# Six later groups of dummy TensorE products left out at the start of an eight-core graph kernel, pair 0's incidence moved to the front of VectorE

## Chip, cores and metric

One Trainium2 chip, all 8 cores (two dies of four). Each core works on a batch of 16 graphs of its own and the cores never speak to each other. The metric is device microseconds of the slowest core, from the start of the launch to its end. For this kernel a difference under about 0.2% (0.45 us) can't be told from no change.

## What is computed

128 graphs of 128 nodes and 256 features go through four graph blocks, each added to its input and followed by a layer norm. `adj` is a 128x128 weighted adjacency, the same in all four:

```python
x = _layernorm(x + _L0_gnn_ref(x, adj, ...))   # three GCN layers: adj @ (x W) + b, relu between
x = _layernorm(x + _L1_gnn_ref(x, adj, ...))   # hypergraph convolution, 256 -> 512 -> 256
x = _layernorm(x + _L2_gnn_ref(x, adj, ...))   # q, k, v; softmax over nodes of row sums; w * v
x = _layernorm(x + _L3_gnn_ref(x, adj, ...))   # exp of leaky_relu, normalised; three hops
```

In the second block the incidence is `H = (adj != 0)`, each hyperedge has the size `H.sum(axis=1)`, and `H B^-1 H^T` is the 128x128 matrix that the kernel calls k.

## The kernel before

A core's 16 graphs are 8 pairs, and every step works on one pair (256 columns). The five engines run in parallel, each through a list of its own. The lists come from the tables `PE_PLAN`, `ACT_PLAN`, `DVE_PLAN`, `POOL_PLAN` and `SP_PLAN`: a step has one number for each pair, `in_order` sorts all of an engine's steps by that number, and the engine issues them in that order. The numbers are nothing but sort keys. No engine waits for a time; it waits on semaphores for the steps that it reads from. Of `"k": (8.94, 12.42, ...)` the first number places pair 0's k, the second pair 1's.

Products of inputs in float32 (`ax`, `k`) stand in the trace as two records each. The weight products split both sides into a high and a low part and use three fp32r products (`mm3`, lines 591 to 593, of 256 columns each).

The first steps on the data, for pair 0, are these:

- SP issues the loads: adjT of pair 0, x_in of pair 0, adjT of pair 1, w2, x_in of pairs 1 and 2, adjT of pair 2, w3 and so on. ACT issues w1.
- DVE: `setup_w1` makes the low part of w1 (L1057), `incidence` writes incT and the hyperedge sizes (L1157, two instructions and their accumulator reads), `edge_inv` is its reciprocal (L1163).
- POOL: `inc_w` (L1420) and `weight` (L1414) make incT_w.
- PE: `k` (L712, two products), which waits for both of POOL's; `ax` (L654, four products), which waits for adjT and x_in; then `h1` (twelve products), which waits for w1's low part and for axT's, which ACT (L855) and DVE (L1116) make of ax's bank in two halves for pair 0. Then pair 1's k, pairs 1 and 2's ax, and pair 0's s2, the first row `w_hi,h1T_hi`.

Ahead of all that PE issues products of the identity with itself, whose result nobody reads. Nine single ones stand at the start (`WARM_UP`, L842). Further ones stand in the list as steps `setup_fill0` to `setup_fill5`, each of which takes the next PSUM bank and issues `FILL = 3` products:

```python
def fill(name):

    bank = take(name, None)
    for _ in range(FILL):
        mm(bank[:, 0:P], ident[:], ident[:], start=True, stop=True)
```

`take` hands out the eight banks in turn and waits until the step that had the bank eight turns before has been read; a bank that a fill had is free at once.

Of the kernel before, what the change touches and what calls it, by code (L numbers as in the profile page):

```python
# [22 lines left out]
CORES = 8  # L23
WARM_UP = 9
FILL = 3
FILLS = 6
P = 128
G = 2
EPS = 1e-5
# [3 lines left out]


PE_PLAN = {
    "setup_fill5": 4.53,
    "setup_fill3": 5.76,
    "setup_fill4": 7.00,
    "setup_fill1": 7.64,
    "setup_fill2": 8.29,  # L40
    "k": (8.94, 12.42, 22.15, 33.98, 70.96, 82.17, 102.65, 108.98),
    "ax": (9.38, 12.85, 13.72, 17.61, 35.12, 38.26, 48.30, 56.52),
    "setup_fill0": 10.24,
    "h1": (11.01, 15.99, 19.34, 26.47, 39.12, 43.71, 55.11, 69.56),
    "s2": (14.58, 20.74, 24.85, 32.58, 45.11, 52.30, 75.85, 82.61),
    "deg": (17.39, 26.26, 47.38, 64.10, 81.09, 94.06, 113.12, 119.03),
# [66 lines left out]
}  # L113
DVE_PLAN = {
    "setup_w1": 4.98,
    "incidence": (5.58, 8.41, 15.65, 16.00, 30.30, 41.29, 77.68, 99.91),
    "edge_inv": (5.98, 8.81, 16.28, 22.77, 39.01, 52.77, 84.24, 100.31),
    "ax_lo": (10.46, 14.68, 18.23, 24.02, 36.83, 42.63, 51.58, 61.35),
    "setup_w2": 11.43,
    "h1_lo": (13.30, 19.71, 23.02, 29.70, 43.23, 50.30, 64.92, 78.48),  # L120
# [1424 lines left out]
```

## Time and profile before

| | |
|---|---|
| median of 3 runs | 224.62 us (224.52 to 224.63) |
| the profiled execution's own time | 224.44 us |
| its span, slowest core (cores 1 and 6) | 222.6 us |
| spans of all cores | 221.3 to 222.6 us |
| PE busy in the span | 213.2 us (96%) |
| DVE, ACT, POOL busy | 76%, 71%, 57% |
| chain of work that ended last | PE 92%, POOL 3%, issue 2%, DVE 1% |

How to read it: the profile is of one execution, and its page is of core 1, one of the two slowest. Times within it run from the span's start. The execution's own time is 1.84 us longer than the span, which is what lies around it. A busy PE isn't a PE at its full rate: busy is the time in which at least one product is in flight, so a product that takes twice as long at a lower clock counts as busy too. Records of products overlap, so the spacing of their starts, not their length, is what one costs in a row of them.

### The profile page before, as it was taken

Reading aid. Unit: us, or ns where it says so; the run is one execution under the profiler, and the core shown is the slowest. Engines: PE = TensorE matmul, PEld = TensorE weight load, DVE = VectorE, ACT = ScalarE, POOL = GpSimd, SP = SyncE. Lnnn points to the kernel's source line nnn. Section 1 sums busy time; section 2 is a strip of 40 time slices with the busy share of each in tenths; the row PEclk is TensorE's granted clock in tenths of the full one; section 3 lists DMA queues with packets and bytes.
Section 4 is the critical chain, followed back from the end, with each engine's and each line's share of the span. In section 5 each row is a group of like instructions: output and inputs, shape, how many; then the busy total and the mean of one; then the engine's idle time right before and its main releaser. Section 6 shows DMA issues by size and latency. Waiting matters only on the chain.

```text
span 222.6 us, 5344 instructions; the slowest of 8 cores (221.3 to 222.6 us)
## 1 busy us (share of the span) xinstructions
PE 213.2 (96%) x1656; PEld 207.4 (93%) x1656; DVE 170.0 (76%) x531; ACT 157.8 (71%) x374; POOL 127.6 (57%) x236
## 2 busy tenths in 40 slices
PE   7999999999999999999999999999999999999960
PEld 7999979999998999999999999999999999999940
DVE  0255664888687979597888986889979879987884
ACT  3077866899897479795688827888847778877740
POOL 1201473979999759893657548482375335346063
PEclk9999999999999999999999999999999999999996
DMA  5989451301000000000000000000000100201112
GB/s 137 284 251 187 160 141 41 82 3 49 3 0 0 4 1 3 0 0 3 1 0 4 0 0 4 1 0 3 0 3 1 47 4 0 94 6 47 47 50 95
DMA packets 9407, 9.79 MB, mean 44 GB/s; under 512 B 1442, under 2 KB 8100, under 8 KB 9380
## 3 DMA queue, kind: packets, MB, share of 16 engines
q1 hardware_dynamic: 9092, 9.18, 14.7%
q8 instruction: 14, 0.23, 0.4%
q10 hardware_dynamic: 288, 0.27, 0.4%
q14 instruction: 13, 0.11, 0.2%
HBM read 7.35 MB, written 2.10 MB: 42 GB/s over the span
## 4 chain that ended last, share of the span: by engine, by line
PE 92%; POOL 3%; issue 2%; DVE 1%; ACT 0%; POOLq 0%
PE bank L591 20%; PE bank L593 20%; PE bank L592 20%; PE bank L606 6%; PE bank L753 3%; PE bank L654 3%; PE bank L599 3%; PE bank L822 3%; PE bank L828 3%; PE bank L585 2%; PE bank L842 2%; PE bank L712 2%; PE bank L771 1%; PE bank L629 1%; PE bank L805 1%
## 5 line engine op out<-in xcount | busy, mean ns | idle before, releaser
L888 ACT ACTIVATE x<-x,ln_shift,ln_rstd 128x256 f32<-128x256 f32 x48 | 26.1, 595 | 4.2 <-POOL ln_shift L1433 4.2
L1429 POOL TENSOR_TENSOR ln_rstd<-ln_var_eps,neg_half 128x2 f32<-128x2 f32 x31 | 23.7, 765 | 2.6 <-POOL ln_var_eps L1426 0.2
L1426 POOL TENSOR_SCALAR ln_var_eps<-ln_mean_var 128x2 f32<-128x2 f32 x31 | 7.9, 256 | 22.9 <-DVE ln_mean_var L1101 21.6
L960 ACT ACTIVATE h_act<-bank,hyp_b_col 128x256 f32<-128x256 f32 x32 | 13.4, 470 | 9.3 <-PE bank L593 5.8
L591 PE MATMUL bank<-w_hop_hi,x3T_hi 128*128 128x256 f32 x64 | 19.1, 299 | 0.0
L591 PE MATMUL bank<-w2c_hi,hT_hi 128*128 128x258 f32 x64 | 19.1, 298 | 0.0
L591 PE MATMUL bank<-kxT_hi,hyp_w1T_hi 128*128 128x256 f32 x64 | 18.6, 290 | 0.0
L592 PE MATMUL bank<-w2c_lo,hT_hi 128*128 128x258 f32 x64 | 18.1, 283 | 0.0
L593 PE MATMUL bank<-w2c_hi,hT_lo 128*128 128x258 f32 x64 | 18.1, 283 | 0.0
L593 PE MATMUL bank<-w_hop_hi,x3T_lo 128*128 128x256 f32 x64 | 18.0, 281 | 0.0
L592 PE MATMUL bank<-w_hop_lo,x3T_hi 128*128 128x256 f32 x64 | 18.0, 281 | 0.0
L592 PE MATMUL bank<-kxT_lo,hyp_w1T_hi 128*128 128x256 f32 x64 | 17.9, 279 | 0.0
L593 PE MATMUL bank<-kxT_hi,hyp_w1T_lo 128*128 128x256 f32 x64 | 17.9, 279 | 0.0
L1095 DVE BATCH_NORM_STATS2 ln_stats<-x 128x6 f32<-128x256 f32 x48 | 17.7, 412 | 0.0
L1462 POOL TENSOR_TENSOR alphaT<-e_exp,adjT 128x256 f32<-128x256 f32 x8 | 6.0, 749 | 20.0 <-ACT e_exp L1026 20.0
L1109 DVE TENSOR_TENSOR hT_lo<-h_act,hT_hi 128x512 fp32r<-128x512 f32 x16 | 13.2, 828 | 2.8 <-ACT hT_hi L855 2.8
L1420 POOL TENSOR_TENSOR incT_w<-incT,edge_inv 128x256 f32<-128x256 f32 x8 | 5.3, 667 | 14.7 <-DVE edge_inv L1163 14.6
L1407 POOL TENSOR_TENSOR adjT_parts_lo<-adjT,adjT_parts_hi 128x256 fp32r<-128x256 f32 x8 | 7.8, 981 | 8.2 <-ACT adjT_parts_hi L855 8.2
L592 PEld LDWEIGHTS bank<-w2c_lo,hT_hi 128*128 128x128 f32 x64 | 12.2, 190 | 0.0
L593 PEld LDWEIGHTS bank<-w2c_hi,hT_lo 128*128 128x128 f32 x64 | 12.2, 190 | 0.0
L592 PEld LDWEIGHTS bank<-w_hop_lo,x3T_hi 128*128 128x128 f32 x64 | 12.1, 189 | 0.1
L1402 POOL TENSOR_TENSOR x<-x_in,b_b_rows 128x512 f32<-128x512 f32 x8 | 11.5, 1454 | 1.0 <-PE bank L606 0.7
(191 smaller groups left out, 865.7 us busy)
## 6 DMA issues: line engine op xcount, KB each, us to landing
x_in<-in_x SPq DMA_DIRECT2D x8, 256.0 KB, 5.0
out<-y SPq DMA_DIRECT2D x7, 256.0 KB, 2.2
adjT<-in_adjT SPq DMA_DIRECT2D x8, 128.0 KB, 6.2
qkv<-in_w_hop SPq DMA_DIRECT2D x2, 384.0 KB, 8.5
x<-in_w SPq DMA_DIRECT2D x2, 256.0 KB, 6.8
h_act<-in_hyp_w1T SPq DMA_DIRECT2D x1, 512.0 KB, 8.3
y_pair<-in_hyp_w2T SPq DMA_DIRECT2D x1, 512.0 KB, 9.1
w_qkv_raw<-in_w_qkv SPq DMA_DIRECT2D x1, 384.0 KB, 7.8
```

What stands on the lines that cost most here:

```text
L591: mm(dst, lhsT[0], rhs[0], start=start, stop=False)
L592: mm(dst, lhsT[0], rhs[1], start=False, stop=False)
L593: return mm(dst, lhsT[1], rhs[0], start=False, stop=stop)
L606: last = mm(dst[:, at:at + N], src[:, g, c * P:(c + 1) * P], mix[:, g, 0:N], start=True, stop=True)
L888: nc.scalar.activation(buf[p][:, g, :], buf[p][:, g, :], ACT.Identity, bias=shift[n][p][:, g:g + 1], scale=rstd[n][p][:, g:g + 1]).then_in ...
L960: last = nc.scalar.activation(h_act[p][:, h, :], bank_of(f"widen{half}", p)[:, i * G * N:(i + 1) * G * N], ACT.Relu, bias=hyp_b1_col[:, h: ...
L1095: v.bn_stats(stats[n][p][:, g, :], src).then_inc(stated[n].sem, 1)
L1109: v.tensor_tensor(dst, src, hi.bitcast(F32), ALU.subtract).then_inc(done.sem, 1 if done.per == 1 or done is hT_lo else 2)
L1402: gp.tensor_tensor(x1[p][:], x_in[p][:], both(b3_row), ALU.add).then_inc(x_b3_made.sem, 1)
L1407: gp.tensor_tensor(flat(adjT_parts[p][1]), flat(adjTs[p]), flat(adjT_parts[p][0]).bitcast(F32), ALU.subtract).then_inc(adjT_lo.sem, 1)
L1426: gp.tensor_scalar(var_eps[n][p][:], mean_var[n][p][:, :, 1], EPS, None, ALU.add).then_inc(averaged[n].sem, 1)
L1429: gp.tensor_tensor(rstd[n][p][:], var_eps[n][p][:], neg_half[:], ALU.pow).then_inc(rooted[n].sem, 1)
```

## The change

Six groups of three dummy products are taken out of PE's list: five stood ahead of pair 0's k, one between pair 0's ax and h1. The nine single ones stay. On DVE, incidence and edge_inv of pair 0 now stand ahead of `setup_w1`, and those of pair 1 stand behind pair 0's `ax_lo`. Nothing real is added or left out.

```diff
-FILLS = 6
 PE_PLAN = {
-    "setup_fill5": 4.53,
-    "setup_fill3": 5.76,
-    "setup_fill4": 7.00,
-    "setup_fill1": 7.64,
-    "setup_fill2": 8.29,
-    "k": (8.94, 12.42, 22.15, 33.98, 70.96, 82.17, 102.65, 108.98),
-    "ax": (9.38, 12.85, 13.72, 17.61, 35.12, 38.26, 48.30, 56.52),
-    "setup_fill0": 10.24,
+    "k": (5.50, 12.42, 22.15, 33.98, 70.96, 82.17, 102.65, 108.98),
+    "ax": (5.60, 12.85, 13.72, 17.61, 35.12, 38.26, 48.30, 56.52),
 DVE_PLAN = {
     "setup_w1": 4.98,
-    "incidence": (5.58, 8.41, 15.65, 16.00, 30.30, 41.29, 77.68, 99.91),
-    "edge_inv": (5.98, 8.81, 16.28, 22.77, 39.01, 52.77, 84.24, 100.31),
+    "incidence": (4.88, 10.51, 15.65, 16.00, 30.30, 41.29, 77.68, 99.91),
+    "edge_inv": (4.93, 10.56, 16.28, 22.77, 39.01, 52.77, 84.24, 100.31),
```

PE's list at its start, before (in brackets what an instruction waits for; x8 are eight alike; line numbers after the change are 7 lower, as lines went out ahead of them):

```order
L842 MATMUL bank<-ident 128x128 [waits consts_set]
L842 MATMUL bank<-ident 128x128 x8
L585 MATMUL bank<-ident 128x128 x15
L712 MATMUL bank<-incT_w,incT 128x129 [waits weight_set,inc_w_made]
L712 MATMUL bank<-incT_w,incT 128x129
L654 MATMUL bank<-adjT,x_in 128x128 [waits x_loaded0,adj_loaded0]
L654 MATMUL bank<-adjT,x_in 128x128 x3
L585 MATMUL bank<-ident 128x128 x3
L591 MATMUL bank<-axT_hi,w_hi 128x256 [waits ax_lo,weights_lo_dve]
```

And the same place after:

```order
L835 MATMUL bank<-ident 128x128 [waits consts_set]
L835 MATMUL bank<-ident 128x128 x8
L705 MATMUL bank<-incT_w,incT 128x129 [waits weight_set,inc_w_made]
L705 MATMUL bank<-incT_w,incT 128x129
L647 MATMUL bank<-adjT,x_in 128x128 [waits x_loaded0,adj_loaded0]
L647 MATMUL bank<-adjT,x_in 128x128 x3
L584 MATMUL bank<-axT_hi,w_hi 128x256 [waits ax_lo,weights_lo_dve]
```

The rest of PE's list has the same order. As the fills took banks, three later steps near the start wait for another bank's reader: pair 2's ax no longer for `k_sb`, pair 0's s2 for `k_sb` in place of `ax_lo`, the first degree row for `ax_lo` too.

DVE's list at its start, before:

```order
L1057 TENSOR_TENSOR w_lo<-x,w_hi 128x512 [waits weights_hi]
L1157 TENSOR_SCALAR incT,edge_size<-adjT 128x128 [waits adj_loaded0]
L1157 TENSOR_SCALAR incT,edge_size<-adjT 128x128
L1163 RECIPROCAL edge_inv<-edge_size 128x2 [waits inc_made]
L1157 TENSOR_SCALAR incT,edge_size<-adjT 128x128 [waits adj_loaded1]
L1157 TENSOR_SCALAR incT,edge_size<-adjT 128x128
L1163 RECIPROCAL edge_inv<-edge_size 128x2 [waits inc_made]
L1116 TENSOR_TENSOR axT_lo<-bank,axT_hi 128x256 [waits ax_hi] x2
L1057 TENSOR_TENSOR w_lo<-x,w_hi 128x512 [waits weights_hi]
```

And after:

```order
L1150 TENSOR_SCALAR incT,edge_size<-adjT 128x128 [waits adj_loaded0]
L1150 TENSOR_SCALAR incT,edge_size<-adjT 128x128
L1156 RECIPROCAL edge_inv<-edge_size 128x2 [waits inc_made]
L1050 TENSOR_TENSOR w_lo<-x,w_hi 128x512 [waits weights_hi]
L1109 TENSOR_TENSOR axT_lo<-bank,axT_hi 128x256 [waits ax_hi] x2
L1150 TENSOR_SCALAR incT,edge_size<-adjT 128x128 [waits adj_loaded1]
L1150 TENSOR_SCALAR incT,edge_size<-adjT 128x128
L1156 RECIPROCAL edge_inv<-edge_size 128x2 [waits inc_made]
L1050 TENSOR_TENSOR w_lo<-x,w_hi 128x512 [waits weights_hi]
```

Pair 0's incidence has changed places with w1's low part, and pair 1's has gone behind pair 0's axT_lo. ACT, POOL and SP have the lists that they had.

## Rows read from the trace of the kernel before

**Rows 1.** Spans of the cores and their mean granted TensorE clock.

```profile
core 0: 221.3 us, clock 0.989
core 1: 222.6 us, clock 0.992
...
core 4: 221.3 us, clock 0.988
...
core 6: 222.6 us, clock 0.992
core 7: 222.2 us, clock 0.991
```

**Rows 2.** Core 1, PE by stretch: us, busy and records, granted clock, DMA share, GB/s.

```profile
20.00:60.00 40.00, 40.00 (x337) 1.00 0.29 83
60.00:140.00 80.00, 79.61 (x636) 1.00 0.01 2
140.00:212.00 72.00, 72.00 (x538) 1.00 0.06 20
```

**Rows 3.** Core 1, PE in order of time: start us, us from first to last, what, [idle].

```profile
1.52 4.21 PE L842 MATMUL bank<-ident 128*128 128x128 f32 x18 [1.52 <-POOL neg_half L1366]
5.52 4.44 PE L585 MATMUL bank<-ident 128*128 128x128 f32 x30
9.80 0.61 PE L712 MATMUL bank<-incT_w,incT 128*128 128x129 f32 x4
10.25 1.06 PE L654 MATMUL bank<-adjT,x_in 128*128 128x128 f32 x8
11.14 0.83 PE L585 MATMUL bank<-ident 128*128 128x128 f32 x6
11.88 0.37 PE L591 MATMUL bank<-axT_hi,w_hi 128*128 128x256 f32 x1
...
13.39 0.61 PE L712 MATMUL bank<-incT_w,incT 128*128 128x129 f32 x4
13.84 1.95 PE L654 MATMUL bank<-adjT,x_in 128*128 128x128 f32 x16
15.54 0.36 PE L591 MATMUL bank<-w_hi,h1T_hi 128*128 128x256 f32 x1
```

**Rows 4.** Line 842 on core 1: duration ns min/median/max, first and last start.

```profile
L842 PE MATMUL bank<-ident x18: 421/421/581, 1.5 to 5.3; 128*128 128x128 f32 x18
```

**Rows 5.** Core 1, PE by single microseconds, columns as in rows 2.

```profile
6.00:7.00 1.00, 1.00 (x6) 1.00 0.74 242
7.00:8.00 1.00, 1.00 (x9) 1.00 1.08 335
8.00:9.00 1.00, 1.00 (x11) 1.00 0.99 283
```

**Rows 6.** Core 4, the same view at its start and at its end.

```profile
4.00:5.00 1.00, 1.00 (x9) 1.00 0.83 220
5.00:6.00 1.00, 1.00 (x12) 1.00 0.91 260
...
212.60:216.20 3.60, 1.14 (x5) 1.00 0.21 73
216.00:217.00 1.00, 0.00 (x0) 0.60 0.28 96
```

**Rows 7.** Core 4, PE in order of time: pair 0's first s2 product.

```profile
14.15 0.36 PE L591 MATMUL bank<-w_hi,h1T_hi 128*128 128x256 f32 x1
```

**Rows 8.** Core 1, issues on SP in order of time.

```profile
0.73 0.43 SPq L515 DMA_DIRECT2D adjT<-in_adjT  x1
1.22 0.45 SPq L512 DMA_DIRECT2D x_in<-in_x  x1
```

**Rows 9.** Median us to landing of the issues in three narrow windows (0.5:1.19, 1.23:1.6, 3.22:3.3).

```profile
adjT<-in_adjT SPq DMA_DIRECT2D x1, 128.0 KB, 4.1
x_in<-in_x SPq DMA_DIRECT2D x1, 256.0 KB, 6.0
x_in<-in_x SPq DMA_DIRECT2D x1, 256.0 KB, 7.3
```

**Rows 10.** Core 1, DVE in order of time.

```profile
5.29 0.69 DVE L1057 TENSOR_TENSOR w_lo<-x,w_hi 128x512 fp32r<-128x512 f32 x1 [5.29 <-ACT w_hi L855]
5.90 0.28 DVE L1157 TENSOR_SCALAR_CACHE_REDUCE incT<-adjT 128x128 f32<-128x128 f32 x1
...
11.31 0.87 DVE L1116 TENSOR_TENSOR axT_lo<-bank,axT_hi 128x256 fp32r<-128x256 f32 x2 [3.00 <-ACT axT_hi L855]
```

**Rows 11.** Core 1, POOL in order of time.

```profile
7.29 0.19 POOL L1414 COPY incT_w<-adjT 128x2 f32<-128x2 f32 x1
```

## The prediction

> **What bounds the kernel now.** I read the spans of the cores first [rows 1]: they differ by 1.3 us, cores 1 and 6 are last with 222.6, cores 0 and 4 first with 221.3. Then PE by long stretches on core 1 [rows 2]: from 20 to 212 us it is busy 191.6 of 192 us. So PE's list is the bound, and what comes to PE earlier at the start should come out earlier at the end. Then PE in order of time [rows 3], where the reader is to see that the first 11.9 us hold only 1.34 us of real work: the dummies from 1.52 to 9.80, k and ax from 9.80 to 11.14, three dummies more. The issues and landings [rows 8, 9] show what that work waited for: adjT of pair 0 landed at 0.73 + 4.1 = 4.83, x_in of pair 0 at 1.22 + 6.0 = 7.2. Both were there long before 9.80. The groups of fills hold real work back.
>
> Then PE's clock. The view's granted clock reads 1.00 from the span's start, but the products say otherwise. The first 18 records on core 1 last 421 ns [rows 4]; from 4.21 us less 0.42 for the last one and 0.16 for the longer first one, over 17 starts, one costs 0.213 us [rows 3, 4]. The 8 records of pair 0's ax cost 0.89 us, 0.111 each [rows 3]. These are the two levels, 1.2 and 2.4 GHz. The records per microsecond show the rise: 6, then 9, then 11 on core 1, so at about 7.4 [rows 5]; on core 4 already 9 from 4.0 to 5.0 and 12 in the next, so at about 4.6 [rows 6]. All cores had worked on unbroken from 1.52: the rise came 3.1 us after that on core 4 and 5.9 us after it on core 1. The same instructions are done at 14.15 on core 4 and at 15.54 on core 1 [rows 3, 7], 1.39 us apart, and the spans are 1.3 us apart [rows 1]. That is this trace's own experiment on what an earlier start is worth: all of it reaches the end. **It also says that the slowest core is the one whose clock rises last**, and that's the core I sum for.
>
> **The fills ahead of k: what they free.** My mark is the first product of pair 0's s2, 15.54 on core 1 [rows 3]. Work behind it is the same before and after.
>
> - DVE can start incidence at 4.83 in place of 5.90. From there to the end of POOL's copy it took 7.48 - 5.90 = 1.58 us [rows 10, 11]. k can start at 6.4. The nine dummies end at about 5.5, so PE idles 0.9 us.
> - At the lower clock k's 4 records cost 0.85, to 7.25; x_in is there (7.2); ax's 8 cost 1.70, to 8.95. ax thus starts 3.0 us earlier than before.
> - From the middle of ax (10.25 + 0.45 = 10.70) to h1's first product (11.88) passed 1.18 us, the hand-over through ACT and DVE, which PE's clock doesn't touch. After: middle at 8.1, h1 at 9.28. The three dummies that filled this place are gone; they cost nothing then, since PE had to wait anyway, and PE now stands idle 0.33 us there.
> - h1 cost 13.39 - 11.88 = 1.51 us at the upper clock. At the lower I estimate 0.213 / 0.111 = 1.9 times that, 2.9 at most; 256 columns at half the clock would be nearer 2.6, and I use 2.6: to 11.9.
> - Pair 1's k: 0.45 at the upper clock, 0.85 at the lower. Pairs 1 and 2's ax: 1.70 and 3.4. The last load that they need, x_in of pair 2, landed at 3.20 + 7.3 = 10.5 [rows 9], ahead of both.
>
> All at the lower clock, the mark comes at 11.9 + 0.85 + 3.4 = 16.15: 0.6 us later than before. All at the upper clock: k to 6.85, ax from 7.2 (x_in), h1 at 7.2 + 0.45 + 1.18 = 8.83 to 10.34, then k of pair 1 not before 10.7 (below), the mark at 10.7 + 0.45 + 1.70 = 12.85: 2.7 us earlier. **The change is worth -2.7 to +0.6 us, and the clock alone decides where.** For a rise at T between 9.3 and 16.15 the work left at T shrinks by 0.46 of itself, so the mark is at 16.15 - 0.46 (16.15 - T). It breaks even with 15.54 at T = 14.8.
>
> **When does it rise?** This the trace doesn't show, since before nothing broke the work. Bounds: if a break of 0.33 us doesn't count, PE works on from 6.4, and 3.1 to 5.9 us later is 9.5 to 12.3; if it does, it works on from 9.28, and that gives 12.4 to 15.2. With eight cores the slowest is near the upper end of either, 12.3 or 15.2, for marks at 14.4 (-1.1 us) and 15.7 (+0.15). A break of 0.33 in 5.5 us of work is small, and I take a value in between but nearer the first, T = 13.2: mark 14.8, so -0.7 us.
>
> **DVE's move.** For pair 0 it is in the sum: without it DVE would reach incidence at 5.90, and k would start 1.07 us later. w1's low part, 0.69 us [rows 10], now stands behind it and is done near 6.2, while h1 comes at 9.28; 3 us cover it. Pair 1's incidence goes behind axT_lo. axT_lo ended 1.04 us after ax (12.18 against 11.14) [rows 3, 10], so it will end at 10.0 at the lower clock, and with 1.58 more pair 1's incT_w is there at 11.6, just ahead of PE, which gets to it at 11.9. At the upper clock: 7.2 + 1.93 + 1.58 = 10.7 against 10.34, a wait of 0.37 us, in the sum above. Behind it on DVE stands w2's low part, needed at the mark, some 3 us off. PE's changed bank waits all look at readers that ran over 2 us earlier. I cost them at nothing.
>
> The engines behind follow, as they are driven by data, and the weights' later loads had room: cores 0 and 4 are 1.3 us ahead with the same loads. Beyond these 1.3 us it is an assumption, which only the low end of my range uses.
>
> **Sum.** The profiled execution took 224.44 us, 222.6 of it the span; less 0.7 it would be 223.7. The median of the runs is 0.18 above that execution, so the forecast is 224.62 - 0.7 = 223.9 us.
>
> **Rivals.**
>
> *The clock falls back on the cores where it rose early.* At the end of core 4, with 1.14 us of product time in the 3.6 us from 212.6, the granted clock fell at about 216.2, the clock being 0.60 on average in the microsecond from 216 [rows 6]. After the change an early core does k and ax, 1.34 us, in the 3.6 us from 5.1 to 8.7: hardly more. It would then do h1 at the lower clock and rise again 3.1 to 5.9 us after some 8.9. By the sum above its mark is then at 14.3 to 15.5. So no core has kept the early lead, and the slowest is at -0.1 to -0.5: 224.1 to 224.5, mostly no change. The short gap speaks against it: 1.3 us with no product at all, not the 2 us and more of the end.
> The Trainium skill, "TensorE: Matmul & The Clock Gate", section "HAM oscillation", tells of this as a rule: a kernel whose bursts of products are parted by waits for transfers drops to half rate in the wait and begins each burst cold. By that rule the time is this rival's or the next one's; the end of core 4 agrees with it, and no run here has yet shown it at a start.
>
> *The clock rises too late on the slowest core* (the other side). The 0.9 us before k and the 0.33 before h1 may both undo what the work before them had gained towards a rise, and then T can be beyond 14.8. At T = 16.15 or a little more the mark is 0.6 to 0.7 us late: 225.3. It decides from T = 14.8 on. For it: the low clock on core 1 outlasted 5.5 us of unbroken work. Against: h1, k and ax are 6.9 us of such work at the lower clock, longer than any core needed before.
>
> *The gain is there and is lost later*, to ACT or a load: 224.6. Against it stand rows 1 with rows 3 and 7, as told.
>
> **How the numbers follow.** Forecast's mechanism (clock up by 13.8, mark at least 0.45 us earlier, 222.3 to 224.15): 0.55, its likeliest value 223.9. Clock falls back or rises at 13.8 to 15.8, or the gain is lost: 0.26, nearly all within 0.2%. Rises later still, or one of these with a late load: 0.19, 225.1 to 225.6. The range: the low end is T = 11 (16.15 - 2.4 = 13.8, or -1.75), rounded to 223.0; the high end, 225.1, leaves out only the tail of the slower rival.
>
> **What would show it.** Right: k at about 6.4 and ax at 7.2 to 7.3 on core 1; records of 421 ns or so in h1 on the late cores and 11 records a microsecond from 13 us at the latest; the mark at about 14.8 on the slowest core; span 221.9. Wrong: k's product waiting beyond 6.8; on cores 0 and 4 records of the long kind in h1 (the clock fell back); long ones in s2 on any core (rise after 14.8); PE waiting for pair 1's k by over 0.5 us; or the spans not following the marks.

## The result and the profile after

| | before | after |
|---|---|---|
| median | 224.53 us (20 runs, 224.15 to 224.69) | 224.09 us (20 runs, 223.45 to 224.71) |
| ratio after / before, 95% interval | | 0.9985 (0.9978 to 0.9992) |
| the profiled execution | 224.44 us, span 222.6 | 224.36 us, span 222.6 |
| busy in the span: PE, DVE, ACT, POOL | 96%, 76%, 71%, 57% | 95%, 76%, 71%, 58% |

The kernel is faster by 0.15%, which is 0.3 to 0.4 us, with an interval that leaves zero out. That is half of the forecast 0.7 us, on its side and inside its range. Among the prediction's classes the result stands between two. The time lies in the first one's 222.3 to 224.15 (chance 0.55), and in the trace the clock was up by 13.8 us on every core. But that class also asked for a mark at least 0.45 us earlier, and on the slowest core it came 0.22 us earlier; a gain of 0.15% is what the second class (0.26) calls within 0.2%. Two runs, of 243 and 253 us, in which some cores show a mean clock of 0.88 or less, are left out of all medians, ratios and means in this document.

The median hides more than it shows. The spans of the cores in the profiled execution after (core, us from the first to the last instruction, mean granted TensorE clock; the others lie between 220.7 and 221.4 us):

```profile
core 0: 222.6 us, clock 0.992
...
core 4: 222.0 us, clock 0.980
...
core 6: 220.3 us, clock 0.991
...
```

Against [rows 1] the first core now ends 1.0 us earlier and the last one when it did before. The slowest core is now core 0, but it is another from run to run: before and after, each of the eight was the slowest at least once. Every run lists the spans of its cores, so this can be averaged over runs, for all eight cores, for the slowest and for the fastest of each run. The last column counts the core executions whose mean clock was below 0.9835, a value that no core of before showed (0 of 184 in one set of runs, 0 of 160 in another); core 4 above is one.

| | runs | mean of all cores | slowest | fastest | clock below 0.9835 |
|---|---|---|---|---|---|
| before, first chip | 23 | 221.94 | 222.60 | 221.33 | 0 of 184 |
| before, second chip | 20 | 221.99 | 222.65 | 221.40 | 0 of 160 |
| after | 20 | 221.18 | 222.38 | 220.20 | 12 of 160 |

The two sets of before differ by 0.05 us, which gives an idea of what another chip can add. The average core gained 0.76 us. That it is close to the forecast of 0.7 confirms nothing, since the forecast was for the slowest core, and that one gained 0.22. The kernel's time is that of the slowest of eight, and the spread between fastest and slowest went from 1.3 to 2.2 us. **The gain is there, and by the spans two thirds of it are lost to scatter.**

On the page of the slowest core, the chain that ended last is still mostly PE's, but with 87% in place of 92%. Followed back, it now leaves PE at 13.10 us, where pair 1's k waited for POOL's copy; before, it ran through k, ax and the dummies back to 1.52 us:

```profile
PE 87%; POOL 2%; issue 2%; DVE 1%; ACT 0%; POOLq 0%
```

PE in order of time on core 0, after, from the start to the mark (columns as in [rows 3]; line numbers are 7 lower than before):

```profile
1.52 4.21 PE L835 MATMUL bank<-ident 128*128 128x128 f32 x18 [1.52 <-POOL neg_half L1359]
7.37 1.20 PE L705 MATMUL bank<-incT_w,incT 128*128 128x129 f32 x4 [1.65 <-POOL incT_w L1407]
8.37 1.91 PE L647 MATMUL bank<-adjT,x_in 128*128 128x128 f32 x8
10.45 0.49 PE L584 MATMUL bank<-axT_hi,w_hi 128*128 128x256 f32 x1 [0.17 <-DVE axT_lo L1109]
...
11.97 0.28 PE L586 MATMUL bank<-axT_hi,w_lo 128*128 128x256 f32 x1
13.10 0.68 PE L705 MATMUL bank<-incT_w,incT 128*128 128x129 f32 x4 [0.85 <-POOL incT_w L1407]
13.62 1.95 PE L647 MATMUL bank<-adjT,x_in 128*128 128x128 f32 x16
15.32 0.37 PE L584 MATMUL bank<-w_hi,h1T_hi 128*128 128x256 f32 x1
```

The dummies after the first nine are gone. k (line 705) waited 1.65 us for POOL, and starts at 7.37, 2.4 us before the 9.80 of [rows 3]. k's and ax's products are of the slow kind (ax: 8 records in 1.91 us). The first record of h1 lasts 0.49 us and the others 0.28: the clock rose within it, at about 10.7. Then PE waits 0.85 us for pair 1's incT_w. The mark is at 15.32; core 1 of before had 15.54. Pair 1's and 2's ax take the same 1.95 us as in [rows 3], so the changed bank waits cost nothing there.

The same places on core 6, the first to end:

```profile
6.53 0.68 PE L705 MATMUL bank<-incT_w,incT 128*128 128x129 f32 x4 [1.16 <-POOL incT_w L1407]
7.09 1.13 PE L647 MATMUL bank<-adjT,x_in 128*128 128x128 f32 x8
8.80 0.36 PE L584 MATMUL bank<-axT_hi,w_hi 128*128 128x256 f32 x1 [0.58 <-DVE axT_lo L1109]
11.04 0.68 PE L705 MATMUL bank<-incT_w,incT 128*128 128x129 f32 x4 [0.59 <-POOL incT_w L1407]
```

Here the clock was up before k, whose four records last 0.68 us and not 1.20. On core 2 it was up before k too, although all of the first dummies had been at the lower level:

```profile
1.52 4.21 PE L835 MATMUL bank<-ident 128*128 128x128 f32 x18 [1.52 <-POOL neg_half L1359]
6.88 0.68 PE L705 MATMUL bank<-incT_w,incT 128*128 128x129 f32 x4 [1.15 <-POOL incT_w L1407]
```

There it rose while PE waited for k. Core 6's mark is at 13.27, 2.05 us ahead of core 0's, and its span is 2.3 us shorter. Over all eight cores the marks are 15.32, 13.57, 13.50, 14.21, 14.83, 14.28, 13.27 and 14.31, and span less mark is between 207.0 and 207.3, as it was before (222.6 - 15.54 = 207.1 on core 1, 221.3 - 14.15 = 207.1 on core 4). So nothing behind the mark gives or takes: what follows is about the first 15 us alone.

### The profile page after: what moved, and what is told of

Read it like the earlier page. It is cut to its first block, busy times and chain, and to the rows that moved or that the text cites. A ratio compares the mean times of both kernels' runs of the same rounds, so it can differ in the third digit from the quotient of the medians.

```text
span 222.6 us, 5273 instructions; the slowest of 8 cores (220.3 to 222.6 us)
## 1 busy us (share of the span) xinstructions
PE 210.5 (95%) x1620; PEld 204.1 (92%) x1620; DVE 169.8 (76%) x531; ACT 157.7 (71%) x374; POOL 128.3 (58%) x236
## 4 chain that ended last, share of the span: by engine, by line
PE 87%; POOL 2%; issue 2%; DVE 1%; ACT 0%; POOLq 0%
PE bank L584 20%; PE bank L586 19%; PE bank L585 19%; PE bank L599 6%; PE bank L746 3%; PE bank L592 3%; PE bank L647 3%; PE bank L815 3%; PE bank L821 3%; PE bank L705 2%; PE bank L764 1%; PE bank L622 1%; PE bank L798 1%; PE bank L731 1%; PE bank L779 1%
## 5 line engine op out<-in xcount | busy, mean ns | idle before, releaser
L1102 DVE TENSOR_TENSOR hT_lo<-h_act,hT_hi 128x512 fp32r<-128x512 f32 x16 | 13.2, 828 | 2.9 <-ACT hT_hi L848 2.8
L1413 POOL TENSOR_TENSOR incT_w<-incT,edge_inv 128x256 f32<-128x256 f32 x8 | 6.0, 752 | 13.9 <-DVE edge_inv L1156 13.7
L584 PEld LDWEIGHTS bank<-w_hop_hi,x3T_hi 128*128 128x128 f32 x64 | 12.1, 188 | 0.1
```

The lines of the kernel that those rows point to most:

```text
L584: mm(dst, lhsT[0], rhs[0], start=start, stop=False)
L1102: v.tensor_tensor(dst, src, hi.bitcast(F32), ALU.subtract).then_inc(done.sem, 1 if done.per == 1 or done is hT_lo else 2)
```

## Four delays inside those 15 us

**POOL's product beside DVE's.** DVE in order of time on core 0, after:

```profile
5.33 0.29 DVE L1150 TENSOR_SCALAR_CACHE_REDUCE incT<-adjT 128x128 f32<-128x128 f32 x1 [5.33 <-DMA adjT<-in_adjT]
...
5.95 0.67 DVE L1050 TENSOR_TENSOR w_lo<-x,w_hi 128x512 fp32r<-128x512 f32 x1
10.73 0.43 DVE L1109 TENSOR_TENSOR axT_lo<-bank,axT_hi 128x256 fp32r<-128x256 f32 x1 [0.43 <-ACT axT_hi L848]
11.07 0.28 DVE L1150 TENSOR_SCALAR_CACHE_REDUCE incT<-adjT 128x128 f32<-128x128 f32 x1
11.68 0.67 DVE L1050 TENSOR_TENSOR w_lo<-x,w_hi 128x512 fp32r<-128x512 f32 x1
```

and POOL on the same core:

```profile
6.18 0.92 POOL L1413 TENSOR_TENSOR incT_w<-incT,edge_inv 128x256 f32<-128x256 f32 x1 [4.46 <-DVE edge_inv L1156]
7.05 0.18 POOL L1407 COPY incT_w<-adjT 128x2 f32<-128x2 f32 x1
11.85 0.98 POOL L1413 TENSOR_TENSOR incT_w<-incT,edge_inv 128x256 f32<-128x256 f32 x1 [4.62 <-DVE edge_inv L1156]
```

Against POOL in the kernel before, core 0:

```profile
6.68 0.61 POOL L1420 TENSOR_TENSOR incT_w<-incT,edge_inv 128x256 f32<-128x256 f32 x1 [4.95 <-DVE edge_inv L1163]
7.91 0.61 POOL L1420 TENSOR_TENSOR incT_w<-incT,edge_inv 128x256 f32<-128x256 f32 x1 [0.48 <-DVE edge_inv L1163]
```

The same product took 0.61 us both times before, and takes 0.92 and 0.98 after; on the other seven cores it is the same, to 0.01 us. Both of the long ones start while a low part of the weights (w_lo, 5.95 to 6.62 and 11.68 to 12.35) is being made on DVE. Before, w1's low part stood ahead of the incidence and was over when POOL began; the change put it behind, and so beside POOL's product.

**Pair 1's incidence.** It now stands behind pair 0's axT_lo on DVE, starts at 11.07 on core 0, and reaches PE at 13.10, 2.03 us later, when h1's last product had been gone for 0.85 us. The other cores waited from 0 (core 4) to 0.69 us (core 3).

**The landing of adjT.** With nothing held back, pair 0's incidence starts when adjT is there. Core 3 and core 4, after:

```profile
4.21 0.29 DVE L1150 TENSOR_SCALAR_CACHE_REDUCE incT<-adjT 128x128 f32<-128x128 f32 x1 [4.21 <-DMA adjT<-in_adjT]
5.60 0.29 DVE L1150 TENSOR_SCALAR_CACHE_REDUCE incT<-adjT 128x128 f32<-128x128 f32 x1 [5.60 <-DMA adjT<-in_adjT]
```

**The clock.** Core 4, after, PE by stretch (us, busy and records, granted clock, DMA share, GB/s):

```profile
5.10:7.60 2.50, 0.37 (x3) 1.00 1.07 306
8.00:9.00 1.00, 1.00 (x9) 0.74 1.13 316
9.00:10.00 1.00, 0.83 (x5) 0.50 0.82 254
...
11.00:12.00 1.00, 1.00 (x7) 0.56 1.02 297
```

This core had been at the upper level early (its k's four records take 0.68 us). But k came late there, at 7.64, since DVE had adjT at 5.60 only: in the 2.5 us from 5.1 PE had 0.37 us of products, all of them the last dummies. The granted clock of the microsecond from 8 is 0.74, so it fell at about 8.5 (0.48 of it at 1.00, the rest at 0.50), in the middle of ax, and came back at 11.9. This is the rival in which the clock falls back, on one core of eight. Core 6, which waited 1.16 us for k after an early rise, kept the clock, and so did core 1 after 1.29 us; core 4 had waited 2.17 us.

## The experiments

All of the kernels below compute everything that the reference asks for. They differ in dummies, in the order of DVE's work and in one wait. Ratios are against the kernel before, run beside each of them. Means of spans are set against the same columns for before and after in the table above.

### The two parts of the change, each alone

Fills out as in the change, DVE's order as before:

```
-    "incidence": (4.88, 10.51, 15.65, ...
-    "edge_inv": (4.93, 10.56, 16.28, ...
+    "incidence": (5.58, 8.41, 15.65, ...
+    "edge_inv": (5.98, 8.81, 16.28, ...
```

> The fills are left out as in the change, but VectorE keeps the order that it had before. Two theories of why the change brought little. Theory A: the fills held real work back by over 2 us, but leaving them out lets the clock rise later, and the move on VectorE costs PE a wait at pair 1's k (0.5 to 0.85 us in the trace after) in return for an earlier pair 0. Theory B: the move on VectorE is what brought the gain, and the fills' place is worth nothing either way, since an idle PE at the lower clock loses as much as it saves. By A pair 1's k no longer waits, and pair 0's k starts at 6.8 to 7.8 us instead of 6.3 to 7.6, since incidence stands behind w1's low part again: the slowest core ends 0 to 0.5 us later than the change's and some core's clock falls back more often, as the gap ahead of k is longer; 224.3 to 225.0. By B the whole gain is gone and more: 224.6 to 225.0. The two differ in the mean over the cores' spans: 221.2 to 221.6 by A, 221.9 as before by B.

224.79 us, ratio 1.0015 (1.0005 to 1.0026), 11 runs. Mean of all cores 221.46, slowest 222.99, fastest 220.25; clock below 0.9835 in 24 of 88. The average core gains 0.48 us, and yet the kernel is slower than before. Core 0 of its profiled execution, its k and then PE by stretch:

```profile
7.85 1.12 PE L705 MATMUL bank<-incT_w,incT 128*128 128x129 f32 x4 [2.63 <-POOL incT_w L1407]
```

```profile
7.00:8.00 1.00, 0.15 (x1) 0.97 1.02 310
8.00:9.00 1.00, 1.00 (x6) 0.50 0.99 284
...
11.00:12.00 1.00, 1.00 (x8) 0.82 0.95 277
```

Here k waited 2.63 us, and the clock fell at 7.94, just behind k's start, and was at 0.50 for over 3 us. Core 7 of it, PE in order of time:

```profile
7.25 1.20 PE L705 MATMUL bank<-incT_w,incT 128*128 128x129 f32 x4 [1.52 <-POOL incT_w L1407]
...
10.33 0.55 PE L584 MATMUL bank<-axT_hi,w_hi 128*128 128x256 f32 x1 [0.17 <-DVE axT_lo L1109]
...
12.81 0.41 PE L586 MATMUL bank<-axT_hi,w_lo 128*128 128x256 f32 x1
13.03 0.75 PE L705 MATMUL bank<-incT_w,incT 128*128 128x129 f32 x4
```

All of h1 went at the lower level, 0.41 us a record, and the clock rose at about 13.5. So both courses of the clock exist, each on some cores. Without DVE's move k starts later as well (7.08 to 7.85 us on the eight cores), and on the slowest core the two together outweigh what the fills held back; how much is whose isn't parted here.

The other part alone, on the kernel before:

```
-    "incidence": (5.58, 8.41, 15.65, ...
-    "edge_inv": (5.98, 8.81, 16.28, ...
+    "incidence": (4.88, 10.51, 15.65, ...
+    "edge_inv": (4.93, 10.56, 16.28, ...
```

> All six groups of fills stay, only VectorE's order is the changed one. Theory A (the move costs a wait at pair 1's k): pair 0's k can't start earlier, since the fills end at 8.4 to 9.7 us anyway, so nothing is gained; pair 1's incidence starts behind axT's low part, which ended at 12.18 on the slowest core before, and from there to pair 1's k the trace after has 2.03 us, so k starts at 14.2 in place of 13.39: 0.8 us slower on every core, 225.3 to 225.4. Theory B (the move brought the gain): at or under the time before, 224.0 to 224.5.

225.40 us, ratio 1.0040 (1.0028 to 1.0052), 5 runs; mean 222.87, slowest 223.54, fastest 222.14; none of 40 cores below 0.9835. With k held back by the fills an earlier incidence for pair 0 brings nothing, and the later one for pair 1 costs 0.93 us on the average core. On core 2 of it:

```profile
13.32 0.28 PE L593 MATMUL bank<-axT_hi,w_lo 128*128 128x256 f32 x1
14.18 0.68 PE L712 MATMUL bank<-incT_w,incT 128*128 128x129 f32 x4 [0.58 <-POOL incT_w L1414]
```

Before, the four records of k began right behind h1; here h1's last product starts at 13.32 and k's first at 14.18.

The four kernels as a square, mean of all cores / slowest, less before:

| | DVE as before | DVE moved |
|---|---|---|
| fills in | 0 / 0 | +0.93 / +0.94 |
| fills out | -0.48 / +0.39 | -0.76 / -0.22 |

Neither part is good by itself, and the second is worth -0.28 on the average core and -0.61 on the slowest when the first is there. I had costed it as a help for pair 0 and free for pair 1. The next kernel parts the two.

### The charge of DVE's move taken back

Pair 0's incidence early as in the change, pair 1's as before:

```
-    "incidence": (4.88, 10.51, 15.65, ...
-    "edge_inv": (4.93, 10.56, 16.28, ...
+    "incidence": (4.88, 8.41, 15.65, ...
+    "edge_inv": (4.93, 8.81, 16.28, ...
```

> The change with pair 1's incidence back ahead of pair 0's axT low part, behind w1's low part; pair 0's stays first. Theory A (the wait at pair 1's k is the move's doing): that wait is gone, 0.25 to 0.85 us less on every core, and little is lost in return, as pair 1's adjT lands at 7.1 to 8.2 us and axT's high part comes from 8.2 on. The mean of the cores' spans falls by 0.5 us; the slowest core gains less, 0.2 to 0.5, since it is the one that works at the lower clock: 223.6 to 223.9. Rival: the wait only moves on to pair 1's and 2's ax, whose loads land at 9.1 to 10.9 us: 224.1 as the change.

223.67 us, ratio 0.9978 (0.9958 to 0.9997), 12 runs (223.06 to 224.92); mean 220.52, slowest 222.13, fastest 219.38; 9 of 96 below 0.9835. PE on core 0 of it:

```profile
10.10 0.28 PE L586 MATMUL bank<-axT_hi,w_lo 128*128 128x256 f32 x1
10.22 0.61 PE L705 MATMUL bank<-incT_w,incT 128*128 128x129 f32 x4
```

The wait is gone. Pair 0's part of DVE's move is thus worth 220.52 - 221.46 = -0.94 us on the average core, and pair 1's part 221.18 - 220.52 = +0.66: two thirds of the help were paid back. The slowest core gains 0.25 only against the change, which the scatter between runs doesn't set apart from nothing. Core 1 of the same execution (span 222.7, the others 219.3 to 221.2) shows what still makes a core slow:

```profile
7.54 1.20 PE L705 MATMUL bank<-incT_w,incT 128*128 128x129 f32 x4 [1.81 <-POOL incT_w L1407]
...
13.11 0.41 PE L586 MATMUL bank<-axT_hi,w_lo 128*128 128x256 f32 x1
```

Again the clock stayed low throughout h1.

### Is it DVE's low part that slows POOL?

w1's low part waits until POOL has made pair 0's incT_w; w2's is as it was, as the control:

```
     dve.wait_ge(*hi_made[n])
+    if n == "w1":
+        after(dve, inc_w_made, 0)
```

> The change, and VectorE makes w1's low part only when GpSimd has made pair 0's incT_w. In the trace after, GpSimd's product into incT_w took 0.92 us with w1's low part running on VectorE beside it and 0.98 with w2's, against 0.61 before with VectorE idle. Theory C (the two engines block each other): pair 0's incT_w takes 0.61 again and the way from incidence to k 1.6 us in place of 2.04; pair 1's stays at 0.98, as its neighbour is still there. Where x_in lands later than k ends, this is worth nothing; mean of the cores' spans 220.9 to 221.1 against 221.18, time 223.8 to 224.1. Rival: the duration is the product's own after some other engine's work, and stays at 0.92.

223.88 us, ratio 0.9979 (0.9968 to 0.9989), 12 runs; mean 220.98, slowest 222.18; 6 of 96 below 0.9835. POOL on core 0:

```profile
5.27 0.62 POOL L1415 TENSOR_TENSOR incT_w<-incT,edge_inv 128x256 f32<-128x256 f32 x1 [3.54 <-DVE edge_inv L1158]
9.30 0.98 POOL L1415 TENSOR_TENSOR incT_w<-incT,edge_inv 128x256 f32<-128x256 f32 x1 [3.29 <-DVE edge_inv L1158]
```

and DVE beside them:

```profile
5.99 0.69 DVE L1052 TENSOR_TENSOR w_lo<-x,w_hi 128x512 fp32r<-128x512 f32 x1 [0.87 <-POOL incT_w L1415]
9.14 0.67 DVE L1052 TENSOR_TENSOR w_lo<-x,w_hi 128x512 fp32r<-128x512 f32 x1
```

Pair 0's product is back at 0.62 us with the low part moved behind it; pair 1's, still beside w2's low part, stays at 0.98. On all eight cores pair 0's takes 0.61 or 0.62 us, and pair 1's 0.98 to 1.07. That is the shown cause of 0.31 us of the late start. The average core gains 0.20 us, with a scatter between runs that leaves it anywhere between 0.05 and 0.35.

The Trainium skill, "SBUF — State Buffer", section "Terms", says that DVE and GpSimd share a pair of SBUF ports, locked for a whole instruction, and that the loser blocks fully and doesn't share. The traces agree nearly: after, DVE's low parts end at 6.62 and 12.35, and a product held back in full would end 0.61 us behind that, at 7.23 and 12.96. POOL's ended at 7.10 and 12.83, both 0.13 us sooner.

### Is it the clock that scatters the slowest core?

If so, a few dummies in the place where PE now waits for the first data should bring the spread back down, without holding k back. One group ahead of k and one ahead of h1, otherwise the change:

```
 PE_PLAN = {
+    "setup_fill1": 4.53,
 ...
+    "setup_fill0": 10.24,
```

> The change, and one group of three dummies put back ahead of pair 0's k and one between pair 0's ax and h1. The first costs 0.67 us of PE at the upper clock and 1.28 at the lower, about as long as PE idled there in the trace after (0.5 to 2.2 us); the second fills a gap of 0.17 to 0.6 us. Theory A (breaks in PE's work delay the rise of the clock and cause the fall back): no core falls back, the last rise is back near 7.5 us, and the slowest core's span is 0.5 to 1.0 us under the change's: 223.1 to 223.6. Theory B (dummies only hold real work back): each group costs what it lasts, 224.1 to 224.9.

223.58 us, ratio 0.9961 (0.9945 to 0.9976), 6 runs; mean 220.71, slowest 221.18, fastest 220.22; none of 48 below 0.9835. By the spans the slowest core gains 1.4 us against before and 1.2 against the change. The time shows less because in four of the six runs it is 2.6 to 2.8 us above the longest span, and not 1.8 as in nearly all others.

The group ahead of k alone:

```
 PE_PLAN = {
+    "setup_fill1": 4.53,
```

> The change and only one group of three dummies put back, ahead of pair 0's k; nothing between ax and h1. Theory A1: it is the idle stretch ahead of k (0.5 to 2.2 us in the trace after) that delays the clock, and the gap ahead of h1 (0.17 to 0.6 us) doesn't matter: as with a group in both places, mean of the cores' spans 220.7 and the slowest near 221.2. Theory A2: both gaps matter: mean 220.9 to 221.2, the slowest at 221.8 to 222.4, and a rise later than 9 us on some core.

223.05 us, ratio 0.9952 (0.9936 to 0.9969), 10 runs; mean 220.80, slowest 221.57, fastest 220.18; none of 80 below 0.9835. The spread is 1.4 us, nearly that of before (1.3), with the gain kept. Mean and slowest core lie between the two outcomes expected beforehand. On the slowest core's span the group ahead of h1 is worth 0.4 us, but by the times this kernel is the faster one, so what that group is worth stays open. PE on core 2, one of the two slowest of its profiled execution:

```profile
1.52 4.21 PE L836 MATMUL bank<-ident 128*128 128x128 f32 x18 [1.52 <-POOL neg_half L1360]
5.53 1.49 PE L579 MATMUL bank<-ident 128*128 128x128 f32 x6
7.30 0.79 PE L706 MATMUL bank<-incT_w,incT 128*128 128x129 f32 x4 [0.29 <-POOL incT_w L1408]
...
11.80 0.68 PE L706 MATMUL bank<-incT_w,incT 128*128 128x129 f32 x4 [0.59 <-POOL incT_w L1408]
```

Core 2 worked through its first nine dummies and the added group at the lower level, and the clock rose at k's beginning, at about 7.4. k's wait is 0.29 us, so the group cost nothing there. ax, h1 and the rest run at the upper level. This holds for more than one core: in the traces of the four kernels with dummies added ahead of k (this one, the one before it and the two below) none of the 32 cores comes to h1 at the lower level; in the four traces with the fills out and none put back (the change, its DVE part undone in whole or in part, and the low part behind POOL) 12 of 32 do. So it is shown that the dummies ahead of k bring the clock up in time and the spread down.

### Versions that put it together

Pair 1's incidence early, and two groups ahead of k:

```
 PE_PLAN = {
+    "setup_fill1": 4.53,
+    "setup_fill2": 4.63,
 ...
+    "incidence": (4.88, 8.41, 15.65, ...
+    "edge_inv": (4.93, 8.81, 16.28, ...
```

> Candidate for a better kernel: the change with pair 1's incidence early (that alone brought the mean span from 221.18 to 220.52) and two groups of dummies ahead of pair 0's k, which outlast the wait for the data on every core whose clock is low (2.56 us at the lower clock, 1.33 at the upper). Theory A: PE's work has no long break any more, so the clock is up by 7.5 us on every core as before the change; mean span 220.1, slowest 220.5 to 220.8, time 222.3 to 222.6. Rival: the second group holds real work back on the late cores: slowest 221.0 to 221.5.

222.59 us (5 runs), ratio 0.9922 (0.9905 to 0.9938); mean 220.16, slowest 220.74, fastest 219.52; none of 40 below 0.9835. PE on core 4:

```profile
5.52 2.16 PE L580 MATMUL bank<-ident 128*128 128x128 f32 x12
7.51 0.61 PE L707 MATMUL bank<-incT_w,incT 128*128 128x129 f32 x4
...
11.09 0.61 PE L707 MATMUL bank<-incT_w,incT 128*128 128x129 f32 x4
...
13.24 0.37 PE L586 MATMUL bank<-w_hi,h1T_hi 128*128 128x256 f32 x1
```

No wait of either k, and the mark at 13.24 on a late core, where the change's fastest core had 13.27.

The same with one group ahead of k and one ahead of h1:

```
 PE_PLAN = {
+    "setup_fill1": 4.53,
 ...
+    "setup_fill0": 10.24,
 ...
+    "incidence": (4.88, 8.41, 15.65, ...
+    "edge_inv": (4.93, 8.81, 16.28, ...
```

> Pair 1's incidence early and one group of dummies ahead of k and one ahead of h1. By theory A the mean span is 220.0; the first group (0.67 us at the upper clock, 1.28 at the lower) leaves a break of up to 0.9 us on cores whose first adjT lands late, so in some executions one core rises late: slowest 220.5 to 221.5, time 222.4 to 223.3, more scattered than with two groups ahead of k. Rival: no scatter, then a single group is enough.

222.67 us (6 runs, 221.91 to 224.55), ratio 0.9927 (0.9898 to 0.9956); mean 219.99, slowest 220.87, fastest 219.47; 1 of 48 below 0.9835. Its mean core is 0.17 us better and its slowest 0.13 us worse than with two groups ahead of k; neither difference is clear of the scatter, and the two can't be told apart by time. The one core below 0.9835, with a span of 222.8 in the run of 224.55 us, shows that one group ahead of k doesn't always hold the clock. Both are 0.7% to 0.8% faster than the kernel before, and 0.6% faster than the change.

## Why the prediction was half right

- **PE's list is the bound, and an earlier start reaches the end in full**: right. Span less mark is 207.0 to 207.3 on all cores, before and after.
- **The fills held real work back**: right. k starts between 6.25 (core 3) and 7.64 (core 4), 2.2 to 3.6 us before the 9.80 of [rows 3]; before, the eight cores had started it at 8.43 to 9.80.
- **The slowest core is the one whose clock rises last, and the sum goes by it**: this step fell. It was true while the fills kept all cores busy until both the data and the clock were there: nothing but the rise could differ. With the fills gone, each core's start follows its own landing of adjT (DVE began at 4.21 on core 3 and at 5.60 on core 4), and each has one of three courses of the clock: up before k and kept (cores 1, 2, 6), up only in h1 (0, 3, 5, 7), or up early and lost (4). The slowest is the worst of eight draws from that, not core 1. I had varied one cause and held the others at one core's values.
- **k at 6.4 on the slowest core**: it was 7.37. Of the 0.97 us, 0.50 is adjT landing at 5.33 and not 4.83, 0.32 is POOL's slower product (1.90 us from incidence to the end of the copy, not 1.58), and 0.14 is the step from the copy's end to k, which I left out. k's four records then took 1.00 us to ax, not 0.85.
- **DVE's move costs nothing**: wrong, and the mis-sized term. I looked at who needs w1's low part and found 3 us of cover; I didn't look at what it runs beside, which is where the 0.31 us came from. For pair 1 I had said 0 to 0.37 us of waiting, and it was up to 0.85. Taking it back gains 0.66 us on the average core.
- **The rise at T = 13.2**: too late. It came at about 10.7 on core 0, and by the spacing of h1's products at 10.0 to 11.1 on cores 3, 5 and 7. That is 3.3 to 4.8 us behind the start of k, inside the prediction's first bound of 3.1 to 5.9: the wait of 0.17 us ahead of h1 undid nothing, and T = 13.2 had given weight to it. This error runs the other way and hid the two above. In one sum for core 0: 14.8, plus 1.17 (h1 at 10.45, not 9.28), plus 0.03 (h1 to pair 1's k took 2.65, not 2.62: h1 took 0.82 less with its clock up, and the wait is 0.85), less 0.68 (pair 1's k to the mark at the upper level, 2.22 in place of 2.90), gives 15.32, as measured.
- **The rival in which the clock falls back**: it happened, in the traces on core 4 of the change and on core 0 with DVE's order as before, and by the mean clock on 12 of 160 core executions and on 24 of 88. I had argued against it that PE would be without a product for 1.3 us only. On cores 1 and 6, which waited about as long, the clock was indeed kept; what I had wrong is the wait: 2.17 us on core 4, where adjT landed late, and 2.63 on the other core, where the incidence stood behind w1's low part again. The Trainium skill, "TensorE: Matmul & The Clock Gate", section "HAM oscillation", tells of a kernel whose clock goes down in the waits between bursts of products, so that each burst begins slow. The core with DVE's order as before agrees: its clock fell at 7.94, and k's records took 1.12 us. On core 4 it doesn't fit as well: the fall came 0.84 us into the burst, behind a k at the upper level. As the whole kernel's course it is not borne out: most cores kept the clock.
- **The rival in which the clock rises too late**: not in the profiled execution of the change; shown in two experiments, at about 13.5, with h1 all at the lower level. That is earlier than the break-even of 14.8, but both of these cores came to k at 7.25 and 7.54 and not at 6.4, and their spans, 222.6 and 222.7, are those of the slowest cores before: with the later start the break-even lies near 13.5.
- **The gain is lost later**: no, span less mark stayed the same.

Of the signs that it had named for being wrong, three appeared: k waited beyond 6.8 us (7.37), core 4 has long records in h1, and PE waited for pair 1's k by over 0.5 us (0.85).

So the total came out near because a rise that was 2.5 us sooner than I took paid for a start that was 1.2 us later and a wait of 0.85 us. That these errors cancelled is luck. The experiments back each piece: pair 1's wait (0.66 us on the mean), POOL's blocking (0.20), and the clock (0.8 on the slowest, by three dummies). They don't prove that the late rises and the falls have one cause.

## What to carry to other kernels

Where work starts on data and eight cores are timed by the last, sum the start for the spread of the cores, not for the core that happens to be last before: removing a common hold-up lets every core's own delay through. Dummy products are worth their place in the idle stretch ahead of the first data; here three of the eighteen left out, put back there, gained 0.8 us on the slowest core. Whether they are worth anything behind it is not shown. When an instruction is moved in DVE's order, look at what POOL does beside its new place, as well as at who needs its result.

## What the runs showed of the hardware

- A POOL product of 128x256 elements took 0.61 us alone, and 0.92 to 0.98 us (on three cores of one kernel 1.01 to 1.07) when a DVE operation of 128x512 with two operands in SBUF (0.67 us) ran beside it. DVE's own time did not change (0.67 to 0.69 us).
- The granted clock can fall within the first 10 us, after a start at the upper level: on core 4 with 0.37 us of products in the 2.5 us from 5.1, and 0.84 us, k and the half of ax, from there to the fall at 8.5. It was at 0.50 for 3.4 us.
- The clock can rise while PE has no products: on core 2 after, 18 records of dummies at the lower level, a wait of 1.15 us, and k at the upper.
- The view's granted clock reads 1.00 from the span's start even where the products have the slow spacing (core 0, until 10.7). It is right only from the first recorded change on; the records' length has to be read too.
- In four of six runs of one kernel, and single runs of two others, the time is 2.6 to 2.8 us above the longest span, where nearly all others have 1.8. All three have dummies ahead of k, but the kernel with one group ahead of k alone did not show it in ten runs. What it is stays open.
